# Attention stage reordered on all five engines: where values, residual, statistics, powers and stacks stand in an iteration

## The edit

- TensorE: the transposes of `front` come ahead of `scores(a, 0)`. `values` of quads 2 and 3 both run in the next iteration, after the next batch's `scores(·, 0)`, on either side of the rank matmuls; before, only quad 3 did. The rope matmul comes ahead of the query and key matmuls; `values(a, 0)` comes after v and the transposes of h2, `values(a, 1)` last.
- VectorE: `clip(·, 3)`, the residual add, the statistics and t1 go from the iteration of `back` to the start of the next one (`norm`). h2 comes after `clip(a, 0)`; `dif` moves to `route`; a few small operations are joined (`mif`, `destf` and their casts are gone, two `pd` are one).
- ScalarE: hT ahead of `exps(a, 0)`, `normalise` right after it and not last, `ex` after the copy of queries and keys, h2Ts ahead of aTs.
- GpSimd: the power of the second layer norm and `wog` come first in the iteration, ahead of the four scatters; the add of gbh moves to `route`.
- SyncE: a batch's stacks are read back at the start of the next iteration, not right after they are written; the expert weights are loaded an iteration earlier.

```diff
@@ SyncE @@
             def keys_out(f):
                 need(sp, s["cont_ready"], num(f) + 1)
-                need(sp, s["pv_done"], NQ * num(f) - 2 * NQ + 1)
+                need(sp, stk_in[par(f)], half(f) * (DMA * RG))
...
             def queries_out(f):
+                need(sp, stq_in[par(f)], half(f) * (DMA * RG))
                 sp.dma_start(section(qdram, f, 0, DH), cont[:, par(f), 0, :]).then_inc(s["q_out"], DMA)
-                need(sp, s["sc_done"], NQ * num(f) - NQ)
...
             def stack(dram, dst, arrived, written, f):
                 need(sp, s[written], 3 * DMA * (num(f) + 1))
+                need(sp, s["sc_done"], NQ * num(f) - NQ)
...
+                if vproj:
+                    stack(kdram, stk, stk_in, "k_out", v)
+                    stack(qdram, stq, stq_in, "q_out", v)
+                if front:
+                    keys_out(f)
                 if attn:
                     load_bc(a)
                 if front:
-                    keys_out(f)
                     queries_out(f)
-                    stack(kdram, stk, stk_in, "k_out", f)
-                    stack(qdram, stq, stq_in, "q_out", f)
-                if peeled(i) == B - 1:
+                if peeled(i) == B - 2:
@@ TensorE @@
-                if attn:
-                    scores(a, 0)
                 if front:
...
                     last.then_inc(s["xT_done"], 1)
+                if attn:
+                    scores(a, 0)
                 if back:
-                    values(r, 3)
+                    values(r, 2)
                 if route:
...
                         .then_inc(s["rank_done"], 1)
+                if back:
+                    values(r, 3)
                 if attn:
                     scores(a, 1)
                 if front:
                     need(pe, s["hT_ready"], num(f) + 1)
+                    need(pe, s["rope_ready"], num(f))
...
+                    mm(FB[0:RR, 0:S], wf[:, F_R:F_R + RR], hT[:, par(f), :], start=True, stop=True)\
+                        .then_inc(s["rope_done"], 1)
                     mm(FA[:, 0:S], wf[:, F_Q:F_Q + P], hT[:, par(f), :], start=True, stop=True)
                     mm(FA[:, S:2 * S], wf[:, F_K:F_K + P], hT[:, par(f), :], start=True, stop=True)\
                         .then_inc(s["cont_done"], 1)
-                    need(pe, s["v_ready"], num(v))
-                    need(pe, s["rope_ready"], num(f))
-                    need(pe, s["bank_free"], num(q) + 1)
-                    mm(FB[0:RR, 0:S], wf[:, F_R:F_R + RR], hT[:, par(f), :], start=True, stop=True)\
-                        .then_inc(s["rope_done"], 1)
...
                 if attn:
                     scores(a, 2)
-                    values(a, 0)
                 if vproj:
...
-                if back:
-                    need(pe, s["norm_done"], num(r) + 1)
...
-                    last.then_inc(s["at_done"], 1)
                 if norm:
...
                     last.then_inc(s["h2t_done"], 1)
                 if attn:
+                    values(a, 0)
+                if back:
+                    need(pe, s["norm_done"], num(r) + 1)
...
+                    last.then_inc(s["at_done"], 1)
+                if attn:
                     scores(a, 3)
-                    values(a, 1)
+                if norm:
+                    need(pe, s["h2ts_ready"], num(u) + 1)
...
+                    last.then_inc(s["lg_done"], 1)
                 if back:
...
                     last.then_inc(s["wo_done"], 1)
-                if norm:
...
-                    last.then_inc(s["lg_done"], 1)
                 if attn:
-                    values(a, 2)
+                    values(a, 1)
@@ ScalarE @@
-                if attn:
-                    exps(a, 0)
-                if route:
-                    need(act, s["dif_ready"], num(q) + 1)
-                    af(ex[:, par(q), :], dif[:, :], ACT.Exp).then_inc(s["ex_ready"], 1)
                 if front:
...
                         .then_inc(s["hT_ready"], 1)
-                if pre and not attn:
+                if attn:
+                    exps(a, 0)
+                if pre:
                     normalise(g)
...
                         .then_inc(s["cont_ready"], 1)
+                if route:
+                    need(act, s["dif_ready"], num(q) + 1)
+                    af(ex[:, par(q), :], dif[:, :], ACT.Exp).then_inc(s["ex_ready"], 1)
...
-                if pre and attn:
-                    normalise(g)
@@ VectorE @@
                 if norm:
+                    need(dve, s["ve2_ready"], num(u))
+                    need(dve, s["wo_done"], num(u) + 1)
+                    tt(xall[:, xtile(u)], BK[:, S:S + T * D], xall[:, xtile(u)], ALU.add).then_inc(s["x2_ready"], 1)
+                if back:
+                    clip(r, 3)
+                if norm:
...
+                        last = V.bn_stats(st2[:, t, :], xall[:, xtile(u, t, 1)])
...
+                        last = V.bn_aggr(mv2[:, t, :], st2[:, t, :])
+                    last.then_inc(s["mv2_ready"], 1)
                 if route:
...
                         .then_inc(s["pos_ready"], 1)
+                if norm:
...
+                    last.then_inc(s["t1_ready"], 1)
+                if route:
...
+                    tt(base[:, :], FB[:, 2 * E:3 * E], base[:, :], ALU.add).then_inc(s["bank_free"], 1)
+                if attn:
+                    clip(a, 0)
+                if norm:
...
+                    last.then_inc(s["h2_ready"], 1)
+                if route:
+                    need(dve, s["ex_ready"], num(q))
+                    need(dve, s["rstd3_ready"], num(q) + 1)
...
+                    last.then_inc(s["dif_ready"], 1)
                 if front:
...
                         .then_inc(s["rope_ready"], 1)
+                if route:
+                    need(dve, s["oh_ready"], num(q) + 1)
+                    tt(pd[:, :, :, :], oh[:, par(q), :, :, :],
+                       pos[:, :, :].rearrange("p t (o e) -> p t o e", o=1).to_broadcast([P, T, 2, E]), ALU.mult)\
+                        .then_inc(s["pd_ready"], 1)
                 if back:
...
-                if attn:
-                    clip(a, 1)
                 if route:
...
                 if attn:
+                    clip(a, 1)
                     clip(a, 2)
-                if back:
-                    need(dve, s["wo_done"], num(r) + 1)
-                    tt(xall[:, xtile(r)], BK[:, S:S + T * D], xall[:, xtile(r)], ALU.add).then_inc(s["x2_ready"], 1)
...
-                if attn:
-                    clip(a, 3)
-                if back:
...
-                    last.then_inc(s["t1_ready"], 1)
@@ GpSimd @@
+                if norm:
+                    need(pool, s["mv2_ready"], num(u) + 1)
+                    G.tensor_tensor(ve2[:, :], mv2[:, :, 1], epst[:, 0:T], ALU.add).then_inc(s["ve2_ready"], 1)
...
+                    G.tensor_tensor(rstd2[:, :], ve2[:, :], mhalf[:, 0:T], ALU.pow).then_inc(s["rstd2_ready"], 1)
+                if back:
...
+                        .then_inc(s["wog_ready"], 1)
                 if route:
+                    need(pool, s["gbh_ready"], num(q) + 1)
+                    G.tensor_tensor(xall[:, xtile(q)], xall[:, xtile(q)], gbh[:, :, :].rearrange("p t d -> p (t d)"),
+                                    ALU.add).then_inc(s["base_ready"], 1)
...
-                if back:
-                    need(pool, s["mv2_ready"], num(r) + 1)
-                    G.tensor_tensor(ve2[:, :], mv2[:, :, 1], epst[:, 0:T], ALU.add).then_inc(s["ve2_ready"], 1)
...
-                    G.tensor_tensor(rstd2[:, :], ve2[:, :], mhalf[:, 0:T], ALU.pow).then_inc(s["rstd2_ready"], 1)
```

More of the change, by code:

```diff
@@ L596, in emit @@
                 if attn:
-                    scores(a, 3)
-                    values(a, 1)
+                    values(a, 0)
+                if back:
+                    need(pe, s["norm_done"], num(r) + 1)
+                    for t in range(T):
+                        last = nc.tensor.transpose(BK[:, t * P:(t + 1) * P], at[:, t, :], ident)
+                    last.then_inc(s["at_done"], 1)
+                if attn:
+                    scores(a, 3)
+                if norm:
+                    need(pe, s["h2ts_ready"], num(u) + 1)
+                    if vproj:
+                        need(pe, s["v_ready"], num(v) + 1)
+                    else:
+                        need(pe, s["bank_free"], num(q) + 1)
+                    for t in range(T):
+                        last = mm(FB[:, t * E:(t + 1) * E], h2Ts[:, t * P:(t + 1) * P],
+                                  ws[:, W_R:W_R + E], start=True, stop=True)
+                    last.then_inc(s["lg_done"], 1)
                 if back:
@@ L871, in emit @@
                 if norm:
+                    need(dve, s["ve2_ready"], num(u))
[4 more added lines that the diff above has]
+                if norm:
+                    apart(dve)
+                    need(dve, s["x2_ready"], num(u) + 1)
+                    for t in range(T):
```

(70 more changed lines are left out.)

47 lines of the change are left out of this document (25 added, 22 removed).

## What the kernel has to compute

```python
mod = (silu(c) @ wmod).reshape(16, 6, 1, 128)
sa, ca, ga, sb, cb, gb = (mod[:, n] for n in range(6))
ga, gb = (sign(g) * maximum(abs(g), 0.25) for g in (ga, gb))
h = layernorm(x) * (1 + ca) + sa
x = x + ga * attention(h)        # 16 heads of 8 + 4 (rope), causal
h = layernorm(x) * (1 + cb) + sb
x = x + gb * moe(h)

def attention(h):
    c_q, c_kv = h @ W_DQ, h @ W_DKV
    Q = concat(c_q @ W_UQ, rope(c_q @ W_QR))
    K = concat(c_kv @ W_UK, rope(h @ W_KR) for every head)
    w = softmax(where(causal, clip(Q @ K.T, -80, 80), -inf) / sqrt(12))
    return (w @ (c_kv @ W_UV)) @ W_O

def moe(h):
    n = rmsnorm(h) * norm_weight
    p = softmax(n @ router.T); w, idx = top_k(p, 2); w = w / w.sum()
    out = sum(w[e] * ((silu(n @ gate[e].T) * (n @ up[e].T)) @ down[e].T) for e in idx)
    return h + clip(alpha, -0.5, 2) * out
```

## Where the time went without the edit

| what | before |
|---|---|
| time, median of 3 runs | 525.61 us |
| time of the profiled execution | 525.23 us |
| its span | 523.4 us |
| busy in the span: PE, PEld, DVE, ACT, POOL | 397.5, 320.7, 313.8, 268.0, 248.8 us |
| first and last start of an exp of the attention stage | 34.2, 288.6 us |
| granted TensorE clock, mean of the span | 0.842 |
| ACT waiting for scores (named PE), in all | 46.9 us in 50 waits |
| ACT waiting before an exp with the releaser "remote" | 41.0 us in 11 waits |
| PE waiting for the clip before values | 26.0 us in 13 waits |

### One profiled run, no edit

One profiled execution on the slowest core, in us unless ns is written; L12 is line 12 of the kernel. 1 busy time (PEld: TensorE's weight loads), 2 busy tenths in 40 slices (PEclk: granted clock), 3 DMA queues, 4 the chain that ended last, 5 costly groups with the idle time before them and its releaser, 6 DMA issues. The chain is left out here.

```text
span 523.4 us, 12542 instructions
## 1 busy us (share of the span) xinstructions
PE 397.5 (76%) x3935; PEld 320.7 (61%) x3936; DVE 313.8 (60%) x976; ACT 268.0 (51%) x467; POOL 248.8 (48%) x306
## 2 busy tenths in 40 slices
PE   3649977988789888978896440799999999899300
PEld 1336655665566555755564230799999999899200
DVE  2517988676866777677858463255555554455193
ACT  1427866665667565756554222365656565556000
POOL 3001556556645665456555575044444444344353
PEclk9999988877887788777866755799999999999755
DMA  9366556455444554456433602422222212221294
GB/s 270 58 149 149 143 152 154 102 137 146 110 106 125 141 132 105 114 135 145 106 93 106 278 27 77 121 57 60 57 64 60 58 53 66 57 56 52 68 296 127
DMA packets 56002, 59.04 MB, mean 113 GB/s; under 512 B 7167, under 2 KB 48128, under 8 KB 55712
## 3 DMA queue, kind: packets, MB, share of 16 engines
q1 hardware_dynamic: 51648, 50.15, 37.5%
q0 software_dynamic: 4320, 8.47, 4.9%
HBM read 34.81 MB, written 24.23 MB: 113 GB/s over the span
## 5 line engine op out<-in xcount | busy, mean ns | idle before, releaser
L675 ACT ACTIVATE pt<-SC 128x1536 f32<-128x1536 f32 x64 | 92.9, 1451 | 88.2 <-PE SC L500 46.9
L1152 POOL DMA_INDIRECT ydram<-ysb,xb x71 | 69.8, 983 | 99.1 <-DVE ysb L1044 97.8
L642 PE MATMUL SC<-xTs,wgu 128*128 128x128 f32 x852 | 110.1, 280 | 3.6 <-issue 2.3
L642 PEld LDWEIGHTS SC<-xTs,wgu 128*128 128x128 f32 x852 | 102.6, 195 | 5.6 <-issue 5.2
L522 PE MATMUL OB<-pt,va 128*32 128x256 f32 (+1 forms) x1024 | 65.4, 378 | 35.9 <-DVE pt L867 26.0
L1126 POOL DMA_INDIRECT queue<-pl,dest x64 | 66.0, 1032 | 50.3 <-issue 49.5
L865 DVE SCALAR_TENSOR_TENSOR pt<-pt,cst 128x1024 f32<-128x1024 f32 x64 | 79.0, 1234 | 15.9 <-ACT pt L675 15.7
L500 PE MATMUL SC<-stq,stk 24*128 24x256 f32 (+1 forms) x1024 | 75.1, 403 | 13.8 <-DMA stq<-qdram 9.0
L500 PEld LDWEIGHTS SC<-stq,stk 24*128 24x128 f32 x1024 | 55.7, 219 | 28.2 <-DMA stq<-qdram 9.6
L779 ACT ACTIVATE wgu<-gu,ws 128x704 f32 x71 | 62.0, 875 | 19.1 <-issue 18.9
L522 PEld LDWEIGHTS OB<-pt,va 128*32 128x32 f32 x1024 | 31.3, 120 | 59.3 <-DVE pt L867 29.8
(11 more groups left out here) (150 smaller groups left out, 611.3 us busy)
## 6 DMA issues: line engine op xcount, KB each, us to landing
stk<-kdram SPq DMA_DIRECT2D x64, 96.0 KB
stq<-qdram SPq DMA_DIRECT2D x64, 96.0 KB
xb<-queue SPq DMA_DIRECT2D x71, 65.0 KB, 1.8
kdram<-rope SPq DMA_DIRECT2D x32, 128.0 KB
qdram<-rope SPq DMA_DIRECT2D x32, 128.0 KB
bc<-modrow SPq DMA_DIRECT2D x16, 256.0 KB, 3.3
pt<-ydram SPq DMA_DIRECT2D x16, 256.0 KB, 5.3
gu<-gup SPq DMA_DIRECT2D x1, 2816.0 KB, 11.6
```

What stands on the lines that cost most here:

```text
L642: last = mm(GUB[b[1] % 2][:, n, c * P:(c + 1) * P], wgu[:, b[1] % 2, n, c * P:(c + 1) * P], xTs[:, b[1] % 2, :], start=True, stop=True)
L675: af(pt[:, j, :, 0:S + P], SC[:, :, 0:S + P], ACT.Exp, scale=SCALE).then_inc(s["exp_done"], 1)
L1152: G.indirect_dma_start(ydram, bass.IndirectOffsetOnAxis(xb[:, slot(b), D + 1:D + 2].bitcast(u32), 0), ysb[:, slot(b), :], None, bounds_che ...
```

## Expected

TensorE was taken to bound the attention stage, busy 15.0 of 17.02 us an iteration. A gain of 1.7 us over some 13 iterations, 22 us, off 525.6 gives 503 us, range 485 to 520.

## Measured

Run time went down by 7.3%.

| | before | after |
|---|---|---|
| median of 10 runs | 525.34 us | 497.87 us |
| lowest to highest | 524.71 to 530.42 us | 484.63 to 505.46 us |
| ratio of the two medians | | 0.948 |
| measured ratio, 95% interval | | 0.9273 [0.9193, 0.9353] |
| time of the profiled execution | 525.23 us | 491.12 us |

The kernel is faster by 5 to 7%. The measured ratio counts only those runs of after that lie within 1.5% of its fastest one, and its runs spread over 4%; so the kernels are compared by the median of all runs: 0.948, 27.5 us less. The profiled execution of after is one of its faster ones, 34.1 us under that of before; what is read from its trace is a little more than the median run gained.

What follows compares the result with a forecast made beforehand.

Steps and rivals of the forecast that it cites:

- The idle time is one wait, behind clip 3: Attention stage: TensorE's idle time, about 2 us an iteration, is values of quad 3 waiting 1.91 us for VectorE's late clip.
- The late first exp starts only when TensorE moves again: Attention stage: the next batch's first exp, 3.7 us late, starts only once TensorE moves again after its wait for the clip.
- A clock of 0.88: TensorE in the attention stage: granted clock expected after the change, up from 0.79, making its work 13.5 us an iteration.
- its work is near 12 us at full clock: TensorE in one attention iteration: 15.0 us busy at a clock of 0.79 is 11.9 us of work at full clock.
- At best 0.9 us an iteration: Attention stage: new small waits of 0.9 us added to TensorE's 13.5 us of work, giving an iteration of 14.4 us.
- The gain at best, 2.6 us an iteration: Attention stage: the iteration falls from 17.02 to 14.4 us if the wait goes and the clock reaches 0.88.
- the third that was taken off for VectorE's strict order: Attention stage: VectorE becomes nearly the limit and its order is strict, so only two thirds of 2.6 us, 1.7 us, count.
- 1.7 us were counted for 13 iterations, 22 us: Attention stage: expected gain of 1.7 us in each of some 13 full iterations, 22 us in total.
- The rest stays as it is: Outside the attention iterations: prologue, expert blocks and last pass keep their time.
- the two moves that the sum named: Attention stage: values of quad 2 ahead of TensorE's wait and clip 3 ahead of the statistics, expected to remove the wait.
- The way to the other side: Attention stage: more VectorE work before clips 0 and 1 halts TensorE twice, 0.4 us more an iteration, 531 us; slower 0.13.

## Looking back

### Why the prediction was right in size and half right in its reason

Forecast were 503 us (485 to 520), 22 us less than before; measured were 497.9 us, 27.5 us less, as the median of all runs.

**The main cause.** In each iteration of the kernel before TensorE halted for 1.4 to 2.9 us in front of values of quad 3; after that its granted clock was 0.50 for 6.8 us of the 17.0. The change takes this halt away, and with it half of the slow stretches: from 83 to 250 us there are five where there were ten. The clock in the middle of the stage goes from 0.79 to 0.89, the iteration from 17.06 to 15.46 us. But the halt had three causes that lay over one another: VectorE reached clip 3 late; TensorE's signals reached the other engines 2 to 3 us late while GpSimd issued its four indirect DMAs, so that the next batch's first exp started late; and VectorE's order hung on the logits, whose signal fell into the same burst as soon as TensorE's order was tightened. With clip 3 early alone the old kernel took 522.3 us, with values of quad 2 moved alone 524.8, with both and the head of the iteration (transposes of x ahead of scores 0, hT ahead of exp 0) 516.9, and with the tail as well (logits and output projection ahead of values 1, values 0 behind v) 499.5. In the new kernel, values 1 and the output projection put back ahead of the logits cost 11.5 us (509.4). Clip 3 put behind ranks and t1, later than in either kernel, costs 54 us (552.0). Values of quad 2 put back cost 7.1 us (505.0) by medians whose runs overlap.

**"The idle time is one wait, behind clip 3": this step failed.** The wait was real and its end was read rightly, but a wait shows only what came last. When the clip came early in the old kernel, TensorE waited 1.13 us for it and then 1.16 us for the first exp, in front of scores 1; the clock stayed at 0.80 and the time fell by 3 us.

**"The late first exp starts only when TensorE moves again": wrong.** From 83 to 250 us the two ended within 0.7 us of each other in every iteration, and one was taken for the cause of the other. With the indirect DMAs left out of the kernel before, the exp waited 0.51 us for its scores and not 3.7, while TensorE still stood 2.33 us at the clip. The profile named the release "remote", and the prediction explained it away.

**The clock and the idle time.** A clock of 0.88 was forecast, 0.89 measured, and at it TensorE is busy 13.7 us an iteration where 13.5 were forecast: that its work is near 12 us at full clock, stretched by the lower of two levels, carried the sum. The idle time was mis-sized. At best 0.9 us an iteration were to be left; it is 1.8 us, where it was 2.1. The gain at best, 2.6 us an iteration, did not come, and the third that was taken off for VectorE's strict order covered the difference.

**The sizes.** 1.7 us were counted for 13 iterations, 22 us. In the profiled runs the loop of eight iterations gave 1.60 each, as counted. More came at its ends: 5.8 us in the one iteration before the loop, 8.2 us in the three behind it and 3.8 in the last batch, 30.8 us in all. "The rest stays as it is" missed 3.7 us behind the last exp. That the total came close is partly luck: the two moves that the sum named, values of quad 2 and clip 3, brought 8.5 us in the old kernel even with the head of the iteration added, and 17.4 us came with the tail, for which it had no term.

**The way to the other side.** That VectorE, with more ahead of clips 0 and 1, would halt TensorE twice did not come: from 60 to 240 us TensorE waits 1.6 us in all for a clip before values, and 4.4 us for rope and base, in pieces under 0.8 us. But it was near: with clip 3 behind the statistics, ranks and t1 the same order took 552.0 us, more than the old kernel.

**What did not matter.** With SyncE reading the stacks back in the old place the new kernel took 496.1 us. GpSimd's new order was not tried alone; the old kernel with the other parts of TensorE, ScalarE and VectorE, and with GpSimd and SyncE as they were, was already at 499.5 us, 1.6 us from the new one.

**Open.** Why the new kernel's runs spread over 4% and those of before over about 1%. The clock goes with them: 0.896 over the span of the run of 484.6 us, 0.860 in that of 505.5. Its loop iterations last 14.5 to 16.7 us within one run, those of before 17.0 to 17.2; a drift of the burst against TensorE's signals would do that, but this is only argued. The old kernel with the four parts (499.5 us) took 498.8 to 501.6 us in four runs, with a clock of 0.96 in the middle of the stage and an iteration of 15.60 us. What bounds the iteration there, with TensorE idle for 2.2 us of it in small pieces, was not found.

### What to carry to other kernels

When two waits of an iteration end at about the same time, taking one away shows little; before giving up an edit that brings nothing, look for what took the place of its wait, and add edits until the chain is free. Where GpSimd issues indirect DMAs in a burst, see which of TensorE's signals fall into it: put those that other engines hang on (here the logits) ahead of it or at its start, and give TensorE work there that hangs on nothing. A short idle time of TensorE is to be priced with the slow stretch behind it, here about 2 us of idling and 6.8 us at half clock. The sum of the idle time does not tell: 16.3 us in 130 went with a clock of 0.79, 18.0 us in pieces of at most 1.0 us with 0.96.

### What the runs showed of the hardware

Signals of TensorE are late while GpSimd issues indirect DMAs one behind the other (four in 5.1 us): scores that ended at 171.26 us released their exp only at 174.56, 3.3 us later and 1.28 us after the last of the four; in the 11 iterations of before the delay is 2.3 to 3.3 us. A signal at the start of the burst can be on time: in the new kernel the logits ended at 157.01 us, within the first of the four, and VectorE took them at 157.12. A signal of VectorE in the burst was on time: with clip 3 early in the old kernel it ended at 171.84 us, during the fourth indirect DMA, and values of quad 3 started at 171.89. TensorE itself stutters in the burst, too: in the old kernel with both moves and the head of the iteration a pass of values there was broken up by gaps of 0.29, 0.45 and 1.13 us with no releaser. With the indirect DMAs left out, from 85 to 245 us the first exps waited 0.4 to 0.5 us, and TensorE had no idle time without a releaser among its waits. The mechanism was not found. The Trainium skill, "Perfetto Trace Analysis", section "Per-engine timelines", says that the time until a semaphore update is visible to the other engines is not in the profiled window; the trace agrees, for the 3.3 us stand in no instruction's time, only as a waiter's idle time.
